# Two attention layers on one core: layer 1's key stacks loaded slot by slot, and the odd value tile multiplied on 64 rows at a time

### Which function is being tuned?

```python
# layer 0: x (4, 256, 512), ctx (4, 1601, 512)
q = _lora_linear(x, Wq, Aq, Bq)            # 32 heads x 16
k = _lora_linear(ctx, Wk, Ak, Bk)          # 8 heads x 16, repeated 4 times
v = _lora_linear(ctx, Wv, Av, Bv)
attn = softmax(q @ k.T / 4)
x = x + _lora_linear(attn @ v, Wo, Ao, Bo)
# layer 1
Q, K, V = x @ Wq.T + bq, ctx @ Wk.T + bk, ctx @ Wv.T + bv   # 32 heads x 16
scores = where(mask != 0, Q @ K.T / 4, -inf)
x = x + softmax(scores) @ V @ Wo.T + bo
out = (x - mean) / sqrt(var + 1e-5) * ln_g + ln_b
```

### What was edited?

1. In layer 1 a stack's two slots are loaded by separate DMAs (12 of half the size in place of 6), counted on two semaphores. A `max` product on the first slot waits for that slot alone. The mask rows are loaded for the first three stacks of a batch only (each of the three pairs of slots once), and ahead of the keys.
2. The last value tile is multiplied in 8 pieces on 64 rows (first rows 0 to 63 for all k, then rows 64 to 127) that may stand between other products on halves, in place of 4 matmuls on 128 rows in a row. The second half waits for the first through `s_swap`.
3. A layer 0 stack for units u+3 and u+4 is asked for in the odd unit u (before: for u+2 and u+3, in the even unit u). The keys of the next batch are due one unit earlier, and query products earlier too. Waiting writes of keys and queries are no longer all flushed ahead of each stack; a kind is flushed only where it is needed. The model's load times are changed (layer 0 stack 9000 to 11000 ns; layer 1: 6000 ns for each slot).

```diff
@@ Plan @@
     def step(self, *name):
-        if name[0] == "stack":
-            self.write_keys(None)
         self.steps.append(name)
...
     def pieces(self, name):
         _, n, single = self.tiles_of(name)
-        return 2 * self.KT * n + (self.KT if single is not None else 0)
+        return 2 * self.KT * (n + (single is not None))
...
+    def slot_at(self, unit, m):
+        return (self.first_slot if m < self.CHUNKS // 4 else self.stack_at)[unit]
...
-    LOAD_CTX, LOAD_STACK, LOAD_QUERY, LOAD_ROWS = 5500, 9000, 3000, 6500
+    LOAD_CTX, LOAD_STACK, LOAD_SLOT, LOAD_QUERY, LOAD_ROWS = 5500, 11000, 6000, 3000, 6500
...
-            todo += [(start + (UB - 2) * NT - 5, start + 2, ("k", b, g)) for g in k]
+            todo += [(start + (UB - 3) * NT - 5, start + 2, ("k", b, g)) for g in k]
...
-            todo.append(((2 * pair - 2) * NT - 6, (2 * pair - 3) * NT - 6, ("q", pair)))
+            due = (2 * pair - 2) * NT - (6 if pair >= L0 // 2 and pair % 4 == 0 else NT)
+            todo.append((due, due - NT, ("q", pair)))
...
         else:
-            self.enter("whole", None, self.crossing)
-            end = self.free[0] + cost
-            self.free, self.last, self.crossing = [end, end], end, 0.0
+            half = self.single_half(name)
+            self.enter("half", half, self.crossing)
+            self.spend(half, cost)
+            self.crossing = self.free[half] + self.CROSS if self.at + 1 in self.crossings(name) else 0.0
...
-        elif not self.in_halves(name):
-            self.background()
...
-            for g in range(self.NM // 2):
-                self.ensure("k", self.seq_of(u + 2), g)
             self.ensure("q", (u + 2) // 2)
-            self.write_keys(None)
+            if ("write q", (u + 2) // 2) in [x[1] for x in self.writes]:
+                self.write_keys(None, "write q")
             self.load_queries(u + 2)
-            self.next_stack = u + 2
-            if u in self.rows_at:
-                self.load_stack()
+            self.next_stack = u + 2 if u + 2 >= L0 or u == 0 else u + 3 if u % 2 and u + 3 < L0 else None
+            if self.next_stack is not None:
+                seq = self.seq_of(self.next_stack)
+                for g in range(self.NM // 2):
+                    self.ensure("k", seq, g)
+                if seq in [x[1][1] for x in self.writes if x[1][0] == "write k"]:
+                    self.write_keys(None, "write k")
+                if u in self.rows_at:
+                    self.load_stack()
...
@@ the kernel @@
+    def mask_changes(z):
+        return z >= L0 // 2 and (z - L0 // 2) % UB < 3
...
-        def stack_ready(e, z):
-            e.wait_ge(s_kst[z % 3], kst_loads[z])
+        def stack_ready(e, z, j=1):
+            if z >= L0 // 2:
+                e.wait_ge(s_slot[z % 3], slot_loads[z])
+            if z < L0 // 2 or j:
+                e.wait_ge(s_kst[z % 3], kst_loads[z])
             e.wait_ge(s_kx[z % 3], 32)
...
-                        (t0, tn), k = tile(single), p % KT
-                        if k == 0 and tiles:
-                            e.wait_ge(s_made["v"], made["v", seq, g] - 1)
-                        done = engine.matmul(work[0:tn, 1, tiles * P:(tiles + 1) * P], ctx_sb[:, k, t0:t0 + tn],
-                                             w[:, k, col * P:(col + 1) * P], start=(k == 0 and not tiles),
-                                             stop=(k == KT - 1))
+                        (t0, tn), half, k = tile(single), p // KT - 2 * tiles, p % KT
+                        if half and k == 0:
+                            e.wait_ge(s_swap, plan.swaps["v", seq, g] + 1)
+                        rows = HALF[half]
+                        done = engine.matmul(work[0:tn, 1, tiles * P:(tiles + 1) * P], ctx_sb[rows, k, t0:t0 + tn],
+                                             w[rows, k, col * P:(col + 1) * P],
+                                             start=(half == 0 and k == 0 and not tiles),
+                                             stop=(half == 1 and k == KT - 1))
                         if k == KT - 1:
-                            done.then_inc(s_made["v"], 1)
+                            done.then_inc(s_made["v"] if half else s_swap, 1)
...
-                    stack_ready(e, z)
+                    stack_ready(e, z, j)          # the max products
...
-                    if u >= L0:
+                    if mask_changes(z):           # mask rows, ahead of the keys
...
+                        for j in range(2):
+                            for r, part in KPARTS:
+                                keys = raw(k_dram[seq, part, row + 2 * HD * j:row + 2 * HD * (j + 1), :])
+                                for half in range(2):
+                                    at = 64 * half + HD * r
+                                    engine.dma_start(raw(k_stack[at:at + HD, 2 * g + j, :]),
+                                                     keys.rearrange("(e d) t -> e d t", e=2)[half])\
+                                        .then_inc(s_kst[g] if j else s_slot[g], 16)
```

More of the change, by code:

```diff
@@ L75, in __init__ @@
         self.ctx_now, self.ctx_since, self.chunk_product = [0] * NC, [0] * NC, [None] * NC
-        self.rows_at, self.stack_at, self.arrival = {}, {0: 0.0, 1: 0.0}, 0.0
+        self.rows_at, self.stack_at, self.first_slot, self.arrival = {}, {0: 0.0, 1: 0.0}, {0: 0.0, 1: 0.0}, 0.0
         self.query_at, self.finished_units = {}, 0
@@ L87, in step, with write_keys @@
     def step(self, *name):
-        if name[0] == "stack":
-            self.write_keys(None)
         self.steps.append(name)
-    def write_keys(self, now):
-        while self.writes and (now is None or self.writes[0][0] <= now):
-            self.steps.append(self.writes.pop(0)[1])
+    def write_keys(self, now, *kinds):
+        due = [x for x in self.writes if (x[0] <= now if now is not None else x[1][0] in kinds)]
+        for x in due:
+            self.writes.remove(x)
+            self.steps.append(x[1])
     def tiles_of(self, name):
@@ L149, in read @@
             self.step("read q", name[1])
-            self.writes.append((self.now + 1, ("write q", name[1])))
+            self.writes.append((self.now + 3, ("write q", name[1])))
         else:
@@ L204, in piece @@
                 self.swaps[name] = self.swap_count
+                self.swap_count += self.tiles_of(name)[2] is not None
         self.step(*name, p)
@@ L287, in maximum @@
         bank = self.ring_turn % len(self.ring_owner)
-        self.enter("half", half, max(self.ring_free[bank], self.stack_at[unit], self.query_at[unit]))
+        self.enter("half", half, max(self.ring_free[bank], self.slot_at(unit, m), self.query_at[unit]))
         end = self.spend(half, self.MAX)
@@ L297, in maximum @@
             self.rows_at[unit] = self.vector_free + self.LOAD_ROWS
-            if self.next_stack == unit + 2:
+            if self.next_stack is not None and unit == self.at_unit:
                 self.load_stack()
-    LOAD_CTX, LOAD_STACK, LOAD_QUERY, LOAD_ROWS = 5500, 9000, 3000, 6500
+    LOAD_CTX, LOAD_STACK, LOAD_SLOT, LOAD_QUERY, LOAD_ROWS = 5500, 11000, 6000, 3000, 6500
     STAND, SLOW = 1500, 4000
@@ L364, in prologue @@
         self.step("read mask")
-        self.write_keys(None)
+        self.write_keys(None, "write k", "write q")
         self.load_queries(0)
@@ L454, in work_wait @@
             return None
-        begin = min(self.begins("half", half) for half in range(2))
+        halves = (0, 1) if self.current is None or self.in_halves(self.current[2]) else (self.single_half(self.current[2]),)
+        begin = min(self.begins("half", half) for half in halves)
         return max(0.0, (self.work_free if self.current is None else self.crossing) - begin)
@@ L481, in background, with single_half @@
             self.flush()
-        elif not self.in_halves(name):
-            self.background()
     def in_halves(self, name):
         return self.at < 2 * self.tiles_of(name)[1] * self.KT
+    def single_half(self, name):
+        return (self.at - 2 * self.tiles_of(name)[1] * self.KT) // self.KT
     def crossings(self, name):
@@ L492, in crossings @@
             return (self.KT - 1, 2 * self.KT - 1)
-        n = self.tiles_of(name)[1]
-        return (n * self.KT, 2 * n * self.KT)
+        _, n, single = self.tiles_of(name)
+        return (n * self.KT,) if single is None else (n * self.KT, (2 * n + 1) * self.KT)
     def ensure(self, *name):
@@ L540, in load_stack @@
         self.step("stack", u)
[L541 to L544, removed]
+        both = max(self.arrival, max(self.free) + 2000)
+        self.arrival = both + (self.LOAD_STACK if u < self.L0 else 2 * self.LOAD_SLOT)
+        self.first_slot[u] = both + self.LOAD_SLOT if u >= self.L0 else self.arrival
+        self.stack_at[u], self.stacked, self.next_stack = self.arrival, u, None
+        if u < self.L0:
+            self.stack_at[u + 1], self.first_slot[u + 1], self.stacked = self.arrival, self.arrival, u + 1
```

(37 more changed lines are left out.)

### Where does the old version spend its time?

One profiled execution on the slowest core, in us unless ns is written; L12 is line 12 of the kernel. 1 busy time (PEld: TensorE's weight loads), 2 busy tenths in 40 slices (PEclk: granted clock), 3 DMA queues, 4 the chain that ended last, 5 costly groups with the idle time before them and its releaser, 6 DMA issues.

```text
span 1666.3 us, 42831 instructions
## 1 busy us (share of the span) xinstructions
PE 1581.1 (95%) x17828; PEld 1133.7 (68%) x17828; DVE 1216.4 (73%) x2669; ACT 1005.8 (60%) x1855; POOL 177.6 (11%) x274
## 2 busy tenths in 40 slices
PE   6899999999999999899989999999989999999997
PEld 3657666676666765655667777776767677777763
DVE  2667778677777777678867777588777778778782
ACT  0146666566666666576656666656656666666665
POOL 2000221001221011121211110000000001000000
PEclk8789999999999999999999999999999999999998
DMA  8645542534454233455436455634375346644520
GB/s 218 140 130 143 123 109 81 145 75 93 103 141 122 63 78 84 82 118 138 101 81 124 89 94 90 156 58 81 71 149 85 65 69 123 128 76 71 85 40 14
DMA packets 93970, 168.22 MB, mean 101 GB/s; under 512 B 21900, under 2 KB 70060, under 8 KB 93776
## 3 DMA queue, kind: packets, MB, share of 16 engines
q1 hardware_dynamic: 93776, 165.48, 47.1%
HBM read 114.62 MB, written 48.78 MB: 98 GB/s over the span
## 4 chain that ended last, share of the span: by engine, by line
PE 87%; issue 5%; DMA 2%; DVE 2%; SPq 1%; ACT 1%; POOL 0%; DVEq 0%; POOLq 0%
PE value L1093 23%; PE ring L1057 14%; PE work L1001 13%; PE work L1021 13%; PE score L1070 9%; PE score L1075 7%; PE work L1046 4%; PE work L1115 3%; DVE chunk_max L1240 1%; PE work L1029 1%; DMA m_dram<-m_turned 1%; ACT p_sb L1154 1%; PE work L984 1%; DMA ctx_sb<-ctxT 0%; SPq L1431 0%
## 5 line engine op out<-in xcount | busy, mean ns | idle before, releaser
L1240 DVE TENSOR_REDUCE chunk_max<-ring 128x1 f32<-128x402 f32 x2048 | 1046.0, 567 | 314.1 <-PE ring L1057 304.7
L1154 ACT ACTIVATE p_sb<-score 124x512 f32<-124x512 f32 (+1 forms) x1664 | 929.8, 597 | 546.7 <-PE score L1070 278.8
L1057 PE MATMUL ring<-k_stack,q_stack 64*128 64x402 f32 x2048 | 728.7, 448 | 42.4 <-issue 32.9
L1057 PEld LDWEIGHTS ring<-k_stack,q_stack 64*128 64x128 f32 x2048 | 339.9, 189 | 143.4 <-issue 64.1
L1093 PE MATMUL value<-p_sb,v_sb 124*32 124x256 f32 x6656 | 432.1, 388 | 1.6 <-issue 0.8
L1070 PE MATMUL score<-q_stack,k_stack 64*124 64x512 f32 (+1 forms) x832 | 365.4, 506 | 5.1 <-ACT p_sb L1154 3.3
L1075 PE MATMUL score<-q_stack,k_stack 64*124 64x256 f32 (+1 forms) x1664 | 344.2, 315 | 4.1 <-ACT p_sb L1154 2.0
L1021 PE MATMUL work<-wv,ctx_sb 64*124 64x128 f32 x3840 | 333.4, 276 | 4.8 <-issue 4.7
L1021 PEld LDWEIGHTS work<-wv,ctx_sb 64*124 64x124 f32 x3840 | 317.8, 187 | 9.0 <-issue 6.2
L1001 PE MATMUL work<-ctx_sb,wk 64*128 64x402 f32 x1280 | 295.7, 507 | 2.2 <-ACT full L1165 1.0
L1093 PEld LDWEIGHTS value<-p_sb,v_sb 124*32 124x32 f32 x6656 | 184.5, 110 | 161.0 <-issue 51.9
(11 more groups left out here) (64 smaller groups left out, 365.7 us busy)
## 6 DMA issues: line engine op xcount, KB each, us to landing
k_stack<-k_dram SPq DMA_DIRECT2D x288, 200.1 KB
k_dram<-k_parts SPq DMA_DIRECT2D x60, 402.0 KB, 3.2
ctx_sb<-ctxT SPq DMA_DIRECT2D x24, 992.0 KB, 12.2
q_stack<-q_dram SPq DMA_DIRECT2D x64, 256.0 KB, 3.7
q_dram<-q_parts SPq DMA_DIRECT2D x96, 128.0 KB
k_dram<-k_parts SPq DMA_DIRECT2D x20, 395.0 KB, 3.3
wq<-l_Wq SPq DMA_DIRECT2D x2, 1024.0 KB, 7.4
xt_sb<-xT SPq DMA_DIRECT2D x4, 512.0 KB, 11.6
```

The lines of the kernel that those rows point to most:

```text
L1057: engine.matmul(ring[bank_of["max", u, half, m]][:, 0:MW], q_stack[rows, u % 3, j, q * P:(q + 1) * P], k_stack[rows, 2 * (z % 3) + (u % 2 ...
L1154: engine.activation(p_sb[0:tn, n % PLACES, :], score_bank[n % 2][0:tn, :], ACT.Exp, scale=SCALE).then_inc(s_exp, 1)
L1240: engine.tensor_reduce(chunk_max[:, u % 2, half, m // NM, m % NM:m % NM + 1], ring[bank_of["max", u, half, m]][:, 0:MW], AX.X, ALU.max)\
```

### How long did it take before?

| what | value |
|---|---|
| median of 3 runs | 1661.51 us (1660.65 to 1664.09) |
| profiled execution, its own time | 1668.17 us |
| span of its profile | 1666.3 us |
| PE (TensorE matmul) busy | 1581.1 us (95%) |
| PEld (weight load) busy | 1133.7 us (68%) |
| DVE (VectorE) busy | 1216.4 us (73%) |
| ACT (ScalarE) busy | 1005.8 us (60%) |
| mean granted TensorE clock | 0.967 |
| chain that ended last, by engine | PE 87%, issue 5%, DMA 2%, DVE 2% |

### Faster or slower?

Faster: a run takes 2.3% less time than it did.

The changed kernel takes 1625.64 us (median of 4, 1623.99 to 1630.98); the kernel before, on the same chip, 1662.8 us (1660.65 to 1670.08). The ratio is 0.9768, with a 95% interval of 0.9745 to 0.9792: 37 us faster, where 18.5 us had been predicted. The profiled execution took 1623.99 us and its span is 1622.2 us, 44 us less than the span of before. Some 7 of the 44 us are a difference between executions and not between kernels: the profiled execution of before (1668.17 us) lay 5 us above its median, that of the changed kernel is its fastest.

The account below looks back on a forecast made before the run. TensorE was taken as the bound (busy 95% of the span). Stands of 25 us and tile of 6 to 10 us sum to 31 to 35 us; less 15 us, about 18 us are left: 1643 us, between 1625 and 1661.

Parts of the forecast that it names:

- TensorE is the bound, and stands on late stacks are what can be gained: Whole span: TensorE busy 95%, chain through it 87%; 13 stands, 37.6 us between 50 and 1600 us, mostly read as late stacks.
- 25 of 37.6 us of stands gained, the rest moving to other waits: TensorE's unnamed stands in layers 0 and 1: two thirds of 37.6 us counted as gained, 25 us; the rest moves elsewhere.
- A stand costs its own length: TensorE's stands between 50 and 1600 us: priced by their 37.6 us of length, of which 25 us counted as gained.
- The odd tile saves 6 to 10 us: Odd value tile: 1.13 us on 128 rows against about 0.9 us in the stream, plus drain; 6 to 10 us over 20 products.
- 15 us taken off because another engine would become the limit and a new order scatters: Deduction from the 31 to 35 us sum: ScalarE or VectorE often becomes the next limit, and a new order scatters; 15 us.
- Slower, as twice the key DMAs on SyncE's queue delay the maxima: 1 us a unit, 1672 us: SyncE's queue: doubled key DMAs delay row maxima and context loads, new stands of 1 us per unit, about 1672 us; slower: 0.11.

### Why was the prediction right in its direction and half as large as the gain?

The main cause of the measured 37 us is that TensorE stood less and that its clock was at half for less time: in the two profiled executions 18.9 us of stands and 20.3 us of clock, against 4.7 us of cheaper work (a stand is a time of over 0.1 us with no matmul; the work is what is left, at full clock). But only a part of that belongs to the change. The rest is the order that the search happened to pick, on both sides: with one unrelated number of the plan's model moved, the kernel before took 1647.5 and 1643.1 us in place of 1662.8, and the changed kernel 1637.8 and 1646.7 in place of 1625.6. The means of three orders each are 1651 and 1637 us, 14 us apart; within each three the standard deviation is 10 us, which gives the 14 us a standard error (the likely error of the difference) of about 9. Three orders a side don't rule out that the change itself is worth nothing. The prediction summed 25 us of stands and 6 to 10 us of tile, 31 to 35 us, took 15 us off, and so came to half of the gain. Against the profiled pair (44.1 us) it had the stands 6 us too large, the tile 1 to 5 us too large, no term for the clock (20.3 us), and 15 us of deduction that did not come.

- **TensorE is the bound, and stands on late stacks are what can be gained.** Right. The maxima's waits that the profile puts down to "issue", 32.9 us in the kernel before, are gone in the changed one. That the split of the slots takes away waits is shown in one place: with the order held and each maximum made to wait for both slots again, the wait for layer 1's first stack came back (4.5 us in place of 1.6), and the kernel took 1637.6 us in place of 1625.6, 6.7 us of it stands and 5.0 us clock. The rest of the 14.5 us that layer 1 had waited did not come back. With the slots split but the stacks asked for and the writes flushed as before, such stands were left in layer 0 alone (8.8 us); most mask loads were gone in both kernels, so what the split did for the rest of layer 1, and what the mask loads or the order did, is not shown.
- **25 of 37.6 us of stands gained, the rest moving to other waits.** Right in kind, too large by 6 us. The old ones went entirely, and new ones of 17.7 and 5.8 us came, so the stands fell by 18.9 us. The big one was not foreseen in its place: at the start, where stack and context loads are now issued on SyncE's queue ahead of the first unit's maxima, the scores waited until 94.8 us. What put them there is that waiting writes are no longer flushed ahead of a stack, and not that stacks are asked for earlier: this stack is asked for in the same unit in both kernels. The stand (16.3 to 19.6 us) is in all six measured kernels without the flush and in none of the five with it; all six also ask early, and no run put the flush alone back. Over three orders each the stands hardly differ (58.1 and 55.0 us): the change takes one kind away and pays with another.
- **A stand costs its own length.** The sum priced a stand so, and this was the step that failed first. In or behind 11 of the 14 stands of over 1.2 us that the kernel before had from 200 to 1600 us, the granted clock was 0.50 for 3.4 or 6.8 us, about 24 us lost beside 39.5 us of stands. The sum had no term for it, and in the profiled pair it is worth 20.3 us, the largest term. Not every fall has a stand: in the kernel with slots and tile but everything asked for and written as before, 4 of 7 falls had none of over 0.8 us in the 8 us ahead. The Trainium skill, "TensorE: Matmul & The Clock Gate", section "HAM oscillation — how this bites in real kernels", describes a kernel whose waits for DMAs throttle TensorE, so that the next stretch starts cold; the traces here agree, with the 4.99 us wait and the clock of 0.50 from 863 to 867 us.
- **The odd tile saves 6 to 10 us.** Right in size, with luck in the working: 1.13 us, 0.1 to 0.2 us of drain on either side and 0.9 us in the stream make 0.4 to 0.6 us a tile, 9 to 13 us, and not 0.3 to 0.5; and in the trace of the kernel before, TensorE stood idle for 1.5 us ahead of the 20 tiles, under 0.1 us each. With the order held and only the tile put back on 128 rows, the work at full speed was 9.0 us longer, 0.45 us for each of 20 tiles, and the kernel took 1633.7 us in place of 1625.6. The Trainium skill, "TensorEngine Tiling (Array Packing)", section "Key Properties", says that switching the tiling mode drains TensorE; the 0.45 us a tile agree with that, though no run here separates the drain from the multiplication. Over three orders each the work at full speed fell by 11.0 us, and it is the only term in which the two sets don't overlap. Even that is not the tile alone: in the kernel before with only the tile's part changed, in an order of its own, this work was 1539.2 us, 3 us more than in the kernel before.
- **15 us taken off because another engine would become the limit and a new order scatters.** This was the second step that failed, for the measured order: no other engine became the limit (TensorE's waits for ScalarE and VectorE between 50 and 1600 us were 9.4 us, and 12.7 in the kernel before). Without the deduction the sum of 31 to 35 us would have been near the measured 37 us, but by luck: its missing clock term and its too large stands and tile partly cancel, and the order did the rest. The scatter is real, but it can go either way, and here it went down for after and up for before. Taken off as a loss it was mis-stated; it belonged in the range. In its other two orders the changed kernel took 1637.8 and 1646.7 us, on either side of the predicted 1643 us, which is no merit of the sum.
- **Slower, as twice the key DMAs on SyncE's queue delay the maxima: 1 us a unit, 1672 us.** Maxima were delayed behind a stack, in one stand of 17.7 us and not by 1 us a unit; but that stack is one of layer 0, whose DMAs were not doubled. With everything asked for and written as before, the stand was absent and the kernel took 1631.7 us. The 1672 us don't follow from 1 us a unit either: on the predicted 1643 us, the 32 units of layer 1 give 1675 us and all 64 give 1707 us.

What stays open: how much of the gain another order would keep beyond the tile's 9 us and the slots' 12 us (each shown in one order only), what the mask loads did, what the flush alone would give back, and why the clock stayed at half for 41 us in one order's end and not in another's with a similar one. Taking the tile's part out and searching anew cost 29 us (1654.9 us), taking it out in place 8 us; the 21 us between are the order's.

### What carries over to other kernels?

Where an order comes from a search, measure two or three orders of each side before a gain of 1 or 2% is put down to an edit, and hold the order fixed to price one part of it. Price a stand of TensorE at its length plus half of the stretch at which the clock is granted at half behind it; and look at what a request gets in front of on a queue that issues in order, when it moves up or when the writes that went ahead of it are let wait.

### What did the runs show of the hardware?

The clock's fall is not bound to long stands. In the kernel with slots and tile but everything asked for and written as before, it fell to half at 1034.2 us with no stand of over 0.5 us in the 8 us ahead, as 3 others of its 7 falls between 200 and 1600 us had none of over 0.8 us; over all eleven kernels 8 of 47 falls in that stretch had no stand of over 1.2 us within the 8 us ahead. Windows of that kernel (length; busy us and instructions of PE, PEld, DVE, ACT, POOL; granted clock; DMA share; GB/s):

```profile
1030.00:1034.00 4.00, 3.84 (x24) 2.57 (x24) 4.00 (x10) 3.67 (x8) 0.00 (x0) 1.00 0.69 186
1034.00:1038.00 4.00, 4.00 (x42) 3.99 (x43) 2.67 (x6) 2.13 (x4) 0.00 (x0) 0.57 0.79 165
```

In the changed kernel without the tile's part the clock was at half for 20 us, 17 of them with TensorE busy without a gap; in one order of the changed kernel 27 us near the end ran at 0.52 with TensorE busy for 24 of them. So the share of busy time does not show whether the clock holds. Nor does a count of instructions at half clock show thin work, as each takes longer there: 28 of them filled the 5 us from 765 us, where 40 to 57 had filled 5 us at full clock from 730 to 755 us. Executions of one and the same kernel follow the clock too: the four of the changed kernel took 1623.99, 1624.57, 1626.72 and 1630.98 us at mean clocks of 0.977, 0.976, 0.975 and 0.971.
